# A graph network: the clearing of the matrix of back weights is issued later and in shorter descriptors

### What does this kernel compute?

```python
h = jnp.maximum(_layernorm(x, axis=-1), 0.0)          # x: 3125 nodes x 256
x = x + attention_layers(h, W1, a1, W2, a2, src, dst)  # two layers of graph attention, 50000 edges
h = jnp.maximum(_layernorm(x, axis=-1), 0.0)

# the second network, on that h
h = (h - mean) * jax.lax.rsqrt(var + EPS) * gamma + beta
feat_in = h @ W_in + b_in
feat_out = h @ W_out + b_out
a_in = jax.ops.segment_sum(feat_in[src] * iw[:, None], dst, num_segments=N)
a_out = jax.ops.segment_sum(feat_out[dst] * ow[:, None], src, num_segments=N)   # the way back
a = jnp.concatenate((a_in, a_out), axis=1)
xi = a @ W_x2i + b_x2i
hh = h @ W_h2h
i_i, i_n = jnp.split(xi, 2, axis=1)
h_i, h_n = jnp.split(hh, 2, axis=1)
input_gate, new_gate = jax.nn.sigmoid(i_i + h_i), jnp.tanh(i_n + h_n)
return x + new_gate + input_gate * (h - new_gate)
```

### What does the change do?

The clearing is issued after the edges (`s_in`) and the features (`s_x`) have landed. Each row of 3,625 words is written in five descriptors of 725 words (2.9 KB) from the same fifth of the cleared stretch, and only that fifth is set to zero first. The 25 transfers and their bytes stay as they were.

```diff
@@ gpsimd, opening block
-                    nc.gpsimd.memset(acc[:, 0:NB * TN], 0.0).then_inc(s_blank, 1)
+                    nc.gpsimd.memset(acc[:, 0:NB * TN // 5], 0.0).then_inc(s_blank, 1)
@@ scalar, opening block
                     act.wait_ge(s_blank, 1)
+                    act.wait_ge(s_in, 240)
+                    act.wait_ge(s_x, 16)
                     for k in range(NT):
-                        nc.scalar.dma_start(back[k * (128 * NB * TN):(k + 1) * (128 * NB * TN), :].rearrange("(p r) o -> p (r o)", p=128),
-                                            acc[:, 0:NB * TN]).then_inc(s_zero, 16)
+                        nc.scalar.dma_start(back[k * (128 * NB * TN):(k + 1) * (128 * NB * TN), :].rearrange("(p a r) o -> p a (r o)", p=128, a=5),
+                                            acc[:, 0:NB * TN // 5].unsqueeze(1).to_broadcast([128, 5, NB * TN // 5])).then_inc(s_zero, 16)
                     act.wait_ge(s_wt, 2)
```

### What did one profiled run look like?

How to read it: one execution, slowest core, us unless ns; L and a number is a source line. 1 busy time by engine, 2 the same in 40 slices (tenths; PEclk the granted TensorE clock), 3 DMA queues, 4 the chain that set the end, 5 groups by cost and what they waited for, 6 DMA issues and landing times. The chain is left out here.

```text
span 2818.4 us, 41593 instructions
## 1 busy us (share of the span) xinstructions
PE 1874.6 (67%) x8329; PEld 1150.6 (41%) x8330; DVE 1477.4 (52%) x4260; ACT 485.9 (17%) x1904; POOL 1877.2 (67%) x1744
## 2 busy tenths in 40 slices
PE   0045763787777755401898988961029999999996
PEld 0034661333333335400333333331017777777762
DVE  3036997777777658701555555553014444444456
ACT  0031002555555540000000000010000000000014
POOL 0047885777777778887777777778866666666642
PEclk9996555766766685555655555565559999999999
DMA  9727962333333339622333333333235555555523
GB/s 394 321 68 133 157 113 42 106 104 104 106 105 105 104 51 247 136 0 21 104 105 105 104 105 105 105 55 46 0 98 186 181 167 166 179 178 179 182 84 116
DMA packets 185011, 349.93 MB, mean 124 GB/s; under 512 B 83803, under 2 KB 104467, under 8 KB 178570
## 3 DMA queue, kind: packets, MB, share of 16 engines
q0 software_dynamic: 117152, 165.48, 25.9%
q1 hardware_dynamic: 64218, 137.63, 16.1%
q10 hardware_dynamic: 3600, 46.40, 3.9%
HBM read 282.57 MB, written 66.82 MB: 124 GB/s over the span
## 5 line engine op out<-in xcount | busy, mean ns | idle before, releaser
L1020 POOL DMA_INDIRECT ag_rowb<-z_tab,ag_ixb x832 | 788.1, 947 | 285.8 <-issue 221.1
L1158 PE MATMUL bank<-ag_rowb,ag_selb 128*125 128x257 f32 (+1 forms) x1664 | 705.2, 522 | 377.5 <-DMA ag_rowb<-h_tab,ag_ixb 182.1
L1130 DVE TENSOR_TENSOR acc<-acc,bank 125x261 f32 (+2 forms) x1248 | 528.8, 424 | 508.2 <-PE bank L1158 503.8
L1251 POOL DMA_INDIRECT back<-stage_bw,stage_bp x392 | 631.1, 1610 | 129.4 <-issue 105.8
L1158 PEld LDWEIGHTS bank<-ag_rowb,ag_selb 128*125 128x125 f32 x1664 | 346.6, 240 | 730.7 <-DVE ag_selb L1110 292.4
L1020 POOL DMA_INDIRECT ag_rowb<-h_tab,ag_ixb x416 | 394.8, 949 | 235.2 <-PE bank L1158 122.2
L1162 PE MATMUL bank<-ag_scl,ag_selb 128*125 128x261 f32 x832 | 397.3, 586 | 139.3 <-ACT ag_scl L1040 74.4
L1600 PE MATMUL bank<-hb,base_block 125*125 125x257 f32 (+1 forms) x1450 | 372.8, 380 | 0.0
L1162 PEld LDWEIGHTS bank<-ag_scl,ag_selb 128*125 128x125 f32 x832 | 176.6, 260 | 359.5 <-issue 256.1
L1600 PEld LDWEIGHTS bank<-hb,base_block 125*125 125x125 f32 (+1 forms) x1450 | 271.5, 187 | 44.2
L1040 ACT ACTIVATE ag_scl<-ag_rowb,w_all 128x64 f32<-128x64 f32 x832 | 237.9, 333 | 0.0
(11 more groups left out here) (266 smaller groups left out, 1437.8 us busy)
## 6 DMA issues: line engine op xcount, KB each, us to landing
back<-acc ACTq DMA_DIRECT2D x25, 1812.5 KB, 45.2
base_block<-back SPq DMA_DIRECT2D x25, 1812.5 KB, 8.4
es_rows_l<-row_local SPq DMA_DIRECT2D x104, 256.0 KB
es_rows_o<-row_other SPq DMA_DIRECT2D x104, 256.0 KB
ag_rowb<-z_tab,ag_ixb POOLq DMA_INDIRECT x832, 2.7
ag_rowb<-h_tab,ag_ixb POOLq DMA_INDIRECT x416, 6.0
back<-stage_bw,stage_bp POOLq DMA_INDIRECT x392, 3.0
z_tab<-pr_res SPq DMA_DIRECT2D x50, 125.0 KB
```

Source lines behind the costliest of these rows:

```text
L1020: nc.gpsimd.indirect_dma_start(rows[:, k % RB, 0:D], None, table, bass.IndirectOffsetOnAxis(ap=ix[:, k:k + 1], axis=0)).then_inc(s_rows[k ...
L1130: nc.vector.tensor_tensor(o, o, bank[k % BANKS][0:TN, 0:W], ALU.add).then_inc(s_added, 1)
L1158: nc.tensor.matmul(o[:, 0:W], sel[:, k % RING, :], rows[:, k, 0:W], start=True, stop=True).then_inc(s_product, 1)
L1251: nc.gpsimd.indirect_dma_start(back, bass.IndirectOffsetOnAxis(ap=stage_bp[:, h, k:k + 1], axis=0), stage_bw[:, h, k:k + 1], None, compute ...
```

### How fast was the old version?

| what | us |
|---|---|
| median of 3 runs (2827.58 to 2830.51) | 2828.65 |
| the profiled execution | 2820.22 |
| its span | 2818.4 |
| start of the first copy of the turned weights (ScalarE, line 455) | 155.34 |
| first weight added to `back` (GpSimd, line 1251) | 220.7 |

### What was predicted before the run?

The opening stage was bounded by ScalarE issuing the clearing, then copying the weights: start about 42 us, 109 plus 6 us of clearing, end about 157, ScalarE free about 148, 7 us earlier; 2821 us, range 2810 to 2831.

### Faster or slower?

Change in run time: +0.23%.

| | median us | runs | ratio to the kernel before, 95% interval |
|---|---|---|---|
| before | 2826.03 (2822.90 to 2830.51) | 17 | |
| after | 2833.01 (2830.19 to 2838.70) | 17 | 1.0023 [1.0015, 1.0030] |

The change costs 7.0 us. The profiled execution of the kernel after took 2833.53 us, with a span of 2831.7 us.

What follows compares the result with a forecast made beforehand.

Steps and rivals of the forecast that it cites:

- the change of order: Opening stage: features issued at 9 to 10 us, not 16.2, landing in 28 us; clearing starts at about 42 us.
- which wait would end the block: Opening stage: weights are in long before; ScalarE issues nearly to the clearing's end, then copies them at about 148 us.
- the length of the clearing: Opening stage: 46.4 MB take 109 us at 425 GB/s, plus 6 us, ending at about 157 us.
- The allowance: Clearing in the opening stage: 6 us added for five times as many descriptors and the weights beside them.
- slow case: Opening stage: features land at 46 us, short descriptors run at 23 GB/s an engine, 2838 us; chance of slower 0.12.
- what the queue holds: ScalarE's queue: about 45 us of 14.5 KB descriptors, so about 9 us of 2.9 KB ones if it counts descriptors.
- the 148 us forecast: Opening stage: ScalarE free of issuing at about 148 us and copying the weights then, 7 us earlier than before.

### Why was the prediction wrong?

2821 us was forecast, 7 us faster than 2828.65, with at least 2810 and at most 2831 us. Measured were 2833.01 against 2826.03 us, 7.0 us slower.

**The main cause** is that descriptors of 2.9 KB lower the rate of the clearing from 425 to 342 GB/s (from 422, where both start late), and that ScalarE, whose queue holds only the last 20 us of it, is kept issuing until 158 us. The block cannot end before ScalarE has then copied the weights, though these had been ready since 57 us. With the late start kept and only the 14.5 KB descriptors put back, ScalarE issued to 109.6 us and the kernel took 2801.7 us, 23 us less than the 2824.8 us of the kernel before beside it. The late start is a clear gain; the short descriptors turn it into a loss.

**Right:** the change of order. The features were forecast to be issued at 9 to 10 us and the clearing to start at about 42 us; it was 8.8 and 40.4 us. (The sum behind the 42, features issued by 10 us and 28 us for 3.2 MB at 113 GB/s, gives 38; its other 4 us have no stated source.) Right too was which wait would end the block: no longer the weights' load but ScalarE's own issuing. When SyncE issued 11 of the 25 transfers, with the same descriptors, the copy came at 145.8 us instead of 159.4 and the kernel took 2818.2 us, while transfers went on for another 23 us. (Two queues drained faster as well, 368 GB/s, so the gain is not the queue's room alone.)

**Wrong, the step that failed:** the length of the clearing. It was put at 109 us, 46.4 MB at the 425 GB/s that long descriptors had shown, with 6 us added for five times as many descriptors and for the weights beside them. It took 136 us, 21 more than these 115. The allowance was drawn from nothing that had measured short descriptors in this direction. The trace did hold a warning: the features, in descriptors of 1 KB, ran at 23 GB/s on each of the five engines that the busy share points to, against 27 for the clearing. The forecast used that rate only for its slow case: 127 us of clearing, ScalarE's end at 165 us, 2838 us in all. That case came nearer, but by luck in part: the short stores ran slower still, at 21 GB/s an engine (342 over 16), and the earlier start (40.4 us against 46) and the longer queue made up for it. Reading one stretch five times is not the reason, or a small part of it: with five different stretches the rate was 348 GB/s and one run took 2829.6 us. What makes the short stores slow stays open; that it is their length itself, and not for instance where each one starts in DRAM, was not tried.

The Trainium skill, "DMA: Bandwidth & Descriptors", section Specifications, puts the smallest transfer for full rate at 512 B. The trace disagrees for these stores to DRAM: 2.9 KB gave 342 GB/s, 7.25 KB 414 and 14.5 KB 422 to 425, and the measurement decides.

**Also mis-sized, in the other direction:** what the queue holds. The forecast scaled 45 us of long descriptors down to 9 us of short ones. It was 20 us or a little more: the clearing ended at about 178 us, the issuing at 158, and the median transfer landed 24.4 us after its issue. With 9 us the loss would have been larger. So ScalarE was free 10 us later than the 148 us forecast (21 from the later end of the clearing, less 11 from the queue).

**Left out:** two smaller items. ScalarE's table load of 1.28 us, which ran in idle time before, now stands ahead of the copy. And from the end of the last copy to the first work of the second block it took 7.9 us instead of 4.6. All the variants needed 7 to 9 us there, also the one with short descriptors issued at once. The traces show two 8 KB transfers (in one trace three) of the instruction queue (q14 on the page) in this passage. In the kernel before, whose clearing was over at 124.2 us, they landed 3.2 us after the last copy; after the change, beside the clearing, 6.3 us after it; in the variants, all with some of the clearing still on its way, 5.8 to 7.4 us. The first work on GpSimd follows 1.2 to 1.6 us after they land in every trace. So the longer passage is most likely a wait for instructions behind the clearing; no run tried it by itself. Forecast 148 us for the copy against 155.3; measured 159.4, and 3.3 us more in the passage: 7.4 us later into the second block, against 7.0 us between the medians at the end.

**Also shown:** the short descriptors do what would make them attractive in the old order: beside them the queue of features and weights moves faster, its blocked issue coming free at 113.9 us instead of 138.8. But alone they brought nothing (2825.4 us, ratio 0.9998 [0.9989, 1.0008]): the lower rate held ScalarE to 140 us, the weights were turned and ready to be copied only at 152.6 us, and the second block started at 161.2 us as in the kernel before. Once the clearing waits for the features there is little left to make room for, and only the cost of short descriptors remains.

### What carries over to other kernels?

A bulk transfer that starts after the small urgent loads need not be cut small to let them through; cut it only if something still shares the engines with it, and take the rate at that length from a measurement. Look who issues it: an engine whose queue is full is as busy as one that computes, and work placed behind the last issue waits for nearly the whole transfer. Two queues for one bulk transfer release the issuing engines earlier.

### What did the runs show of the hardware?

- At full busy share, stores to DRAM from one queue ran at 342, 414 and 422 GB/s for 2.9, 7.25 and 14.5 KB per descriptor (80 to 110 us of the late clearings). No single cost per descriptor fits the three.
- From two queues the same 2.9 KB descriptors ran at 366 to 382 GB/s in windows between 60 and 160 us, from one at 338 to 344 between 60 and 150 us (348 to 358 where the five descriptors of a row read different stretches); one trace each. The Trainium skill, "DMA: Bandwidth & Descriptors", section Issuing engines are not separate DMA queues, says that starting transfers on several engines saves only the time to initiate them. Here the rate rose by some 7% too (368 against 342 GB/s), so the trace disagrees; why was not tried.
- What a queue holds goes neither by bytes nor by descriptors alone, by this estimate: median time to landing times the rate is 18.7 MB for 14.5 KB descriptors (44.2 us), 9.8 MB for 7.25 KB (23.7 us) and 8.3 MB for 2.9 KB (24.4 us): about 10 transfers of 128 descriptors in the first two cases, and 4.5 transfers of 640, or 2,900 descriptors, in the third.
- The last 8 KB instruction transfers ahead of the second block landed 3.2 us after the last copy with the transfer engines idle, and 5.8 to 7.4 us after it in the six runs whose clearing was still on its way; that the clearing is the reason was not tried.
